# A two-layer interaction network on one core: tile 0 run like the other three tiles, instead of in partial groups that begin before its gather is complete

**Profile.** One profiled execution on the slowest core, in us unless ns is written; L12 is line 12 of the kernel. 1 busy time (PEld: TensorE's weight loads), 2 busy tenths in 40 slices (PEclk: granted clock), 3 DMA queues, 4 the chain that ended last, 5 costly groups with the idle time before them and its releaser, 6 DMA issues. The chain is left out here.

```text
span 456.9 us, 3876 instructions
## 1 busy us (share of the span) xinstructions
PE 250.0 (55%) x1272; PEld 176.7 (39%) x1272; DVE 205.6 (45%) x312; ACT 181.0 (40%) x287; POOL 150.1 (33%) x160
## 2 busy tenths in 40 slices
PE   2402521002002311023388869995999969999978
PEld 1101210001001100001245448773668748788767
DVE  1405510004000200101557558979799888877610
ACT  1205410001004010000476974667676756765632
POOL 5777777777777777740000000000000000000000
PEclk9999955555555555556578999998899989999999
DMA  6900000000000000000000000000000000000000
GB/s 210 357 7 7 7 7 7 7 7 7 7 7 7 9 7 7 7 4 0 0 0 0 1 0 2 1 1 0 0 2 1 0 1 2 0 1 1 1 1 0
DMA packets 7867, 7.89 MB, mean 17 GB/s; under 512 B 4061, under 2 KB 6685, under 8 KB 7720
## 3 DMA queue, kind: packets, MB, share of 16 engines
q1 hardware_dynamic: 2856, 6.36, 3.8%
q0 software_dynamic: 4992, 1.29, 2.7%
HBM read 7.64 MB, written 0.00 MB: 17 GB/s over the span
## 5 line engine op out<-in xcount | busy, mean ns | idle before, releaser
L342 POOL DMA_INDIRECT emb<-in_tbl,ids x156 | 149.9, 961 | 50.0 <-issue 47.3
L550 DVE TENSOR_TENSOR pairs<-bank,left 128x512 f32<-128x512 f32 (+1 forms) x112 | 77.1, 690 | 134.6 <-remote 81.1
L705 PE MATMUL bank<-parts_t,sel_first 117*128 117x512 bf16 (+1 forms) x56 | 25.2, 524 | 112.9 <-issue 82.9
L372 ACT COPY left<-bank 128x512 f32<-128x512 f32 x40 | 23.4, 586 | 129.6 <-remote 98.9
L381 ACT CAST pairs_hi<-pairs 128x512 fp32r<-128x512 f32 (+1 forms) x104 | 65.0, 626 | 24.2 <-DVE pairs L550 21.5
L563 DVE TENSOR_TENSOR pairs_lo<-pairs,pairs_hi 128x512 fp32r<-128x512 f32 x88 | 60.1, 683 | 2.3 <-ACT pairs_hi L381 1.8
L705 PEld LDWEIGHTS bank<-parts_t,sel_first 117*128 117x128 bf16 (+1 forms) x56 | 4.9, 109 | 132.2 <-issue 99.4
L395 ACT COPY z_sb<-bank 128x320 f32<-128x320 f32 x64 | 44.7, 724 | 22.0 <-PE bank L758 21.6
L536 DVE COPY parts_t<-bank 117x1024 bf16<-117x1024 bf16 x6 | 26.6, 4428 | 50.0 <-issue 41.2
L768 PEld LDWEIGHTS bank<-z_sb,w 128*128 128x128 f32 x312 | 43.5, 201 | 6.7 <-ACT z_sb L395 2.0
L758 PE MATMUL bank<-diag,x_sb 128*128 128x320 f32 x128 | 44.4, 441 | 2.9 <-ACT z_sb L395 2.5
(11 more groups left out here) (73 smaller groups left out, 271.1 us busy)
## 6 DMA issues: line engine op xcount, KB each, us to landing
emb<-in_tbl,ids POOLq DMA_INDIRECT x156
w<-in_w SPq DMA_DIRECT2D x1, 2496.0 KB
wt<-in_wt SPq DMA_DIRECT2D x2, 512.0 KB
w0f<-in_w0f SPq DMA_DIRECT2D x1, 448.0 KB
w0f_mirror<-in_w0f_mirror SPq DMA_DIRECT2D x1, 448.0 KB
w<-in_w SPq DMA_DIRECT2D x1, 448.0 KB
w_mirror<-in_w_mirror SPq DMA_DIRECT2D x1, 448.0 KB
sel_first<-in_sel_first SPq DMA_DIRECT2D x1, 409.5 KB
```

The costliest lines, as they stand in the source:

```text
L342: nc.gpsimd.indirect_dma_start(out=emb[:, t, f * D:(f + 1) * D], out_offset=None, in_=A[f"tbl_{f}"], in_offset=bass.IndirectOffsetOnAxis(a ...
L550: nc.vector.tensor_tensor(pairs[n % PRING][0:r, :], sel_bank("right", n)[0:r, :], left[l % 2][0:r, :], ALU.mult).then_inc(s_pairs, 1)
L705: nc.tensor.matmul(ps_sel[s % AHEAD][0:rows, :], pick, parts_t[p % 2][:, g * GB:(g + 1) * GB, :].rearrange("r b d -> r (b d)"), start=True ...
```

**Timings so far.**

| What | Before |
|---|---|
| Time, median of 3 | 311.8 us (310.38 to 311.81) |
| Span of the profiled execution | 456.9 us |
| TensorE matmul busy | 250.0 us (55%) |
| VectorE busy | 205.6 us (45%) |
| ScalarE busy | 181.0 us (40%) |
| GpSimd busy | 150.1 us (33%) |
| Mean granted TensorE clock | 0.791 |

**Task.**

```python
# 39 tables of 16 columns, 512 rows of ids
e = jnp.stack([tbl_0[ids[:, 0]], ..., tbl_38[ids[:, 38]]], axis=1)    # [512, 39, 16]

def _cin(inputs, weights):            # weights: W0 (1521, 128), W1 (39*128, 128)
    X0 = inputs
    Xi = inputs
    res = []
    for W in weights:
        mi = Xi.shape[1]
        z = jnp.einsum('bmd,bnd->bdmn', X0, Xi)
        z = z.reshape(z.shape[0], z.shape[1], M0 * mi)
        Xi = jnp.einsum('bdp,po->bod', z, W)
        res.append(Xi)
    res = jnp.concatenate(res, axis=1)
    return jnp.sum(res, axis=-1)

z = _cin(e, [L0_rec_W0, L0_rec_W1])                                   # [512, 256]
h = jnp.concatenate([z, dense_ctx], axis=1)
h = jnp.maximum(h @ W_top1 + b_top1, 0.0)
h = jnp.maximum(h @ W_top2 + b_top2, 0.0)
y = h @ W_top3                                                        # [512, 1]
```

**Change tried.** Tile 0 is run like the others: its 39 fields are gathered, prepared once, and its four groups run one after the other, seven steps each, with the shared pair order, the shared weights and one left selection per group. The partial preparations after 23 and 32 fields, the block-by-block steps of tile 0, the constants `sel_first`, `w0f` and `w0f_mirror` with their splitting, and the separate stage between tile 0 and tile 1 are gone. Tile 0's interactions run inside the following group's steps, tile 1 is prepared inside groups 2 and 3, and tile 0's whole second layer runs inside tile 1's steps.

```diff
@@ -47,56 +47,25 @@
 AHEAD = 3
 
 SELS = KT + 1
-FIRSTS = (23, 32)
-KT_SPAN = 2
-SPAN = KT_SPAN * GROUPS
-STEPS_FIRST = len(FIRSTS) * SPAN
-STEPS0 = KT * GROUPS
-assert all(f * (f + 1) // 2 >= (i + 1) * KT_SPAN * P for i, f in enumerate(FIRSTS))
-
-SPLIT_HI, SPLIT_MID, TRANSPOSE, TAKE_T0, TAKE_T1 = 2, 4, 3, 5, 7
-PLAIN_EVERY = 6
 PLAIN_EARLY = (1, 3)
-L2_FIRST = 17
 GS = TILES * GROUPS
 M1, M2 = H1 // P, H2 // P
 
...
-def prep_part(p):
-
-    edges = (0,) + FIRSTS + (NF,)
-    return (0, edges[p], edges[p + 1]) if p <= len(FIRSTS) else (p - len(FIRSTS), 0, NF)
-
...
 def step(n):
 
-    return (n % GROUPS, n // GROUPS) if n < STEPS0 else divmod(n, KT)
-
-
-def steps_of(q):
-
-    return STEPS0 - GROUPS + q + 1 if q < GROUPS else (q + 1) * KT
+    return divmod(n, KT)
 
 
 def plain(n):
 
-
     q, k = step(n)
-    if k == KT - 1:
-        return False
-    return n % PLAIN_EVERY == PLAIN_EVERY - 1 if q < GROUPS else early(q) and k in PLAIN_EARLY
+    return early(q) and k in PLAIN_EARLY
...
-
-def left_of(n):
-    return n if n < STEPS0 else STEPS0 + n // KT - GROUPS
-
-
-def left_from(l):
-
-    return l if l < STEPS0 else (l - STEPS0 + GROUPS) * KT
-
...
-SELECTIONS = [entry for n in range(GS * KT)
-              for entry in ([("left", left_of(n))] if left_from(left_of(n)) == n else []) + [("right", n)]]
+SELECTIONS = [entry for q in range(GS)
+              for entry in [("left", q)] + [("right", q * KT + k) for k in range(KT)]]
...
 def layer2_part(n):
 
-
-    if n < STEPS0:
+    t, i = n // (KT * GROUPS) - 1, n % (KT * GROUPS)
+    if t < 0:
         return None
-    t, i = n // STEPS0 - 1, n % STEPS0
-    if t == 0:
-        m0, share = L2_FIRST + 2 * i, 2
-    else:
-        share = 2 if t < TILES - 2 else 3
-        m0 = (i - KT) * share
+    share = 2 if t < TILES - 2 else 3
+    m0 = (i - KT) * share
     return (t, m0, min(m0 + share, NF)) if 0 <= m0 < NF else None
 
 
...
 def early(q):
 
-    return q % GROUPS == GROUPS - 1 and GROUPS < q < GS - 1
+    return q % GROUPS == GROUPS - 1 and q < GS - 1
...
-            for p in range(PREPS):
-                t, f0, f1 = prep_part(p)
-                for f in range(f0, f1):
+            for t in range(TILES):
+                for f in range(NF):
                     nc.gpsimd.indirect_dma_start(
                         out=emb[:, t, f * D:(f + 1) * D], out_offset=None, in_=A[f"tbl_{f}"],
                         in_offset=bass.IndirectOffsetOnAxis(ap=ids[:, t, f:f + 1], axis=0),
-                    ).then_inc(s_gather[p], 16)
+                    ).then_inc(s_gather[t], 16)
 
         @block.scalar
...
             split_mid(0)
             take_parts_t1(0)
             take_left(0)
-            for n in range(STEPS0):
-                if n < STEPS_FIRST:
-                    p, i = n // SPAN + 1, n % SPAN
-                    if i == SPLIT_HI:
-                        split_hi(p)
-                    if i == SPLIT_MID:
-                        split_mid(p)
-                    if i == TAKE_T1:
-                        take_parts_t1(p)
-                if n + 1 < STEPS0:
-                    take_left(n + 1)
-                first_parts(n + 1)
-            take_x1t(0)
-            take_x1t(1)
-            take_x1(0)
-            for q in range(GROUPS):
-                if q + 1 < GROUPS:
-                    take_x1(q + 1)
-                take_z(q, 0)
-                take_z(q, 1)
-                if q + 2 < GROUPS:
-                    take_x1t(q + 2)
-                if q == GROUPS - 2:
-                    split_hi(prep_of(1))
-                take_z(q, 2)
-                take_z(q, 3)
-                if q == GROUPS - 2:
-                    split_mid(prep_of(1))
-            take_parts_t1(prep_of(1))
-            take_left(STEPS0)
             act.wait_ge(s_wt, 16 * 4)
 
-            for q in range(GROUPS, GS):
+            for q in range(GS):
                 for k in range(KT):
                     n = q * KT + k
 
-                    first_parts(min(n + AHEAD, GS * KT))
+                    first_parts(min(n + AHEAD, STEPS))
                     if k == AHEAD and q < GS - 1:
-                        take_left(left_of(n - k + KT))
-                    if q > GROUPS:
+                        take_left(q + 1)
+                    if q > 0:
                         if k == 0:
                             take_x1t(q - 1)
                         if k == 1:
                             if early(q):
-                                take_parts_t1(prep_of((q + 1) // GROUPS))
+                                take_parts_t1((q + 1) // GROUPS)
                             take_x1(q - 1)
                         if k >= KT - SUB:
                             take_z(q - 1, k - (KT - SUB))
                     if early(q + 1) and k == KT - 3:
...
-            dve.wait_ge(s_w0, 16 * 4)
-            for n, (w, mirror, w_hi, w_lo) in enumerate([(w0f, w0f_mirror, w0f_hi, w0f_lo),
-                                                         (w0, w0_mirror, w0_hi, w0_lo)]):
-                nc.vector.tensor_tensor(w[:, :, :], w[:, :, :], mirror[:, :, :], ALU.add).then_inc(s_w0_sum, 1)
-                dve.wait_ge(s_w0_sum, n + 1)
-                nc.vector.tensor_copy(w_hi[:, :, :], w[:, :, :]).then_inc(s_w0_hi, 1)
-                dve.wait_ge(s_w0_hi, n + 1)
-                nc.vector.tensor_tensor(w_lo[:, 0:KT - 1, :], w[:, 0:KT - 1, :], w_hi[:, 0:KT - 1, :].bitcast(F32),
-                                        ALU.subtract).then_inc(s_w0_parts, 1)
-
-                nc.vector.tensor_tensor(w_hi[0:REM, KT - 1, :], w[0:REM, KT - 1, :],
-                                        w_hi[0:REM, KT - 1, :].bitcast(F32), ALU.subtract).then_inc(s_w0_parts, 1)
+            dve.wait_ge(s_w0, 16 * 2)
+            nc.vector.tensor_tensor(w0[:, :, :], w0[:, :, :], w0_mirror[:, :, :], ALU.add).then_inc(s_w0_sum, 1)
+            dve.wait_ge(s_w0_sum, 1)
+            nc.vector.tensor_copy(w0_hi[:, :, :], w0[:, :, :]).then_inc(s_w0_hi, 1)
+            dve.wait_ge(s_w0_hi, 1)
+            nc.vector.tensor_tensor(w0_lo[:, 0:KT - 1, :], w0[:, 0:KT - 1, :], w0_hi[:, 0:KT - 1, :].bitcast(F32),
+                                    ALU.subtract).then_inc(s_w0_parts, 1)
+
+            nc.vector.tensor_tensor(w0_hi[0:REM, KT - 1, :], w0[0:REM, KT - 1, :],
...
-            for n in range(STEPS0):
-                products(n + 1)
-                if n < STEPS_FIRST:
-                    p, i = n // SPAN + 1, n % SPAN
-                    if i == SPLIT_HI:
-                        split_rest(p)
-                    if i == SPLIT_MID:
-                        split_lo(p)
-                    if i == TAKE_T0:
-                        take_parts_t0(p)
-            for q in range(GROUPS):
-                for j in range(SUB):
-                    spread(q, j)
-            split_rest(prep_of(1))
-            split_lo(prep_of(1))
-            take_parts_t0(prep_of(1))
             dve.wait_ge(s_from_ctx, M1)
 
-            for q in range(GROUPS, GS):
+            for q in range(GS):
                 for k in range(KT):
...
             transpose_parts(0, 0)
             transpose_parts(0, 1)
-            pe.wait_ge(s_w0_parts, 4)
             pe.wait_ge(s_from_ctx, M1)
-            for n in range(STEPS0):
-                selections(picks(n))
-                layer1(n)
-                if n < STEPS_FIRST and n % SPAN in (TRANSPOSE, TRANSPOSE + 1):
-                    transpose_parts(n // SPAN + 1, n % SPAN - TRANSPOSE)
-            turn_x1(0)
-            for q in range(AHEAD):
-                turn_e(q)
-            for q in range(GROUPS):
-                if q + 1 < GROUPS:
-                    turn_x1(q + 1)
-                for j in range(SUB):
-                    interact(q, j)
-                if q + AHEAD < GROUPS:
-                    turn_e(q + AHEAD)
+            selections(AHEAD)
+            pe.wait_ge(s_w0_parts, 2)
             pe.wait_ge(s_w1, 16)
-            transpose_parts(prep_of(1), 0)
-            transpose_parts(prep_of(1), 1)
-            layer2(0, 0, L2_FIRST // 3)
-            selections(SELECTIONS.index(("left", STEPS0)) + AHEAD)
-            layer2(0, L2_FIRST // 3, L2_FIRST)
             pe.wait_ge(s_wt, 16 * 4)
 
-            for q in range(GROUPS, GS):
+            for q in range(GS):
                 for k in range(KT):
                     n = q * KT + k
-                    if q > GROUPS and k == early(q):
+                    if q > 0 and k == early(q):
                         turn_e(q - 1)
                     selections(picks(n))
                     layer1(n)
                     if early(q) and k == 0:
-                        transpose_parts(prep_of((q + 1) // GROUPS), 0)
-                        transpose_parts(prep_of((q + 1) // GROUPS), 1)
-                    if q > GROUPS:
+                        transpose_parts((q + 1) // GROUPS, 0)
+                        transpose_parts((q + 1) // GROUPS, 1)
+                    if q > 0:
                         if k == 1:
```

(174 more changed lines are left out.)

26 lines of the change are left out of this document (1 added, 25 removed).

**After the run.** The edit cost 1.1% of the run time.

| What | Before | After |
|---|---|---|
| Time, median of 4 | 311.44 us (310.38 to 311.81) | 314.87 us (314.05 to 315.00) |
| Ratio after to before | | 1.011, 95% interval 1.0081 to 1.0140 |
| Span of the profiled execution | 456.9 us | 313.1 us |
| TensorE matmul busy | 250.0 us | 226.1 us |
| VectorE busy | 205.6 us | 192.5 us |

A forecast was written before the change was run, and what follows sets the result against it. The kernel was taken to start behind the gathers, then run at its steps' pace. Sums gave 303 us before and 303 to 307 after; with 311.8 measured before, 9 us longer, it predicted 314 us, range 303 to 325.

The forecast's parts named there:

- The first step comes 20 us later: Tile 0's start: with all 39 fields needed instead of 23, its first step moves from about 46 to about 66 us.
- The pipeline's gain is eaten by the wait for tile 1: Tile 0's groups would reach tile 1 at about 112 us, but its last gather, issued at about 101, gives 121 to 123.
- Tile 1's start: Estimated at 122 us before the change and 121 to 123 us after, with 180 us from there to the end either way.
- The terms for before (46, 31, 18.5 and 27.6): Tile 0 before: first step 46, sixteen steps with two preparations 31, last 12 steps 18.5, then 27.6 us to tile 1.
- The 9 us that were missing: Early part of the kernel before: measured 311.8 us against a sum of 303, so something there is 9 us longer.
- slower gathering: One reading of the 9 us: if gathering is slower, the change pays it again on tile 0 and tile 1.
- stalls in tile 0's partial stage: Other reading of the 9 us: stalls in the old tile 0 stage, which the wait for tile 1's gather absorbs.
- My strongest way to the other side: The 9 us are stalls in tile 0's partial stage, absorbed by the wait for tile 1's gather; ends at 304 us.
- "Up to 4 us" for the second layer in tile 1: Tile 1 carries all 39 fields of tile 0's second layer instead of 22, up to 4 us of TensorE work.

The follow-up runs named there:

- second trace of the kernel before: The kernel before, unchanged, traced again for a trace that agrees with its timed span; measured 311.44 us, span 309.3 us.

**Why the prediction was right.**

The forecast was 314 us with slower as the likeliest outcome; 314.9 us was measured, 1.1% slower.

**Main cause.** Tile 1 can't start before its own gathers have landed, at about 105 us in either form, so the faster form of tile 0 can win little time on tile 1's start; and the work that had run between tile 0 and tile 1, with tile 0's multilayer part behind it, now stands later and lengthens tiles 1 and 2 by more than that. The new form starts tile 0 20.2 us later and takes it from its first left factors to tile 1's first step in 61.8 instead of 84.3 us, 22.5 us less. 10 of these 61.8 us are idle: ScalarE waits from 95.5 to 105.4 us for tile 1's last gather. That leaves tile 1 starting 2.3 us earlier than before, while tiles 1 and 2 take 6.1 us more. 6.1 less 2.3 is the loss, 3.8 us in the traces and 3.4 us in the times. With 12 gathers of tile 1 replaced by early plain copies the new kernel took 303.2 us, 11.7 us less than with them, so the wait is what keeps it from being faster than the kernel before.

**The first step comes 20 us later: right.** Forecast about 66 instead of 46 us, from the gathers' pace. The first left factors stood at 65.3 us against 45.1 us. In the old form this costs its full price: with only the start of tile 0 delayed to that of the new kernel, the kernel before took 331.6 us, 20 us more.

**The pipeline's gain is eaten by the wait for tile 1: right.** With tile 0 ready 20 us earlier and tile 1's gathers in their old places, the new kernel took 313.5 us, 1.4 us less than without; the wait grew from 10.0 to 28.8 us. The gather of tile 1, not tile 0's start, sets tile 1's start.

**Tile 1's start: the size was off on both sides.** I put it at 122 us before and at 121 to 123 us after, so no difference. The terms for before (46, 31, 18.5 and 27.6) add up to 123, and the sum of 303 us goes by that. The second trace of the kernel before has it at 129.4 us, the trace after at 127.1 us. Before, the mis-sized term was the 31 us for the first sixteen of tile 0's 28 steps, with two further preparations in them: it measured 39.4 us. Each of the two preparations halts the steps for two evictions of 4.45 us, and between 60 and 85 us the mean granted clock was only 0.70. After, the last gather was issued at 103.2 us where I had put 101, it landed at 105.4 us, and 21.7 us passed from there to tile 1's first step, where I had counted 20.

**The 9 us that were missing: half right, and the rest luck.** The sum for the kernel before gave 303 us against 311.8 us measured, and I named two readings: slower gathering, or stalls in tile 0's partial stage. It was mostly the stage. The sixteen steps took 8.4 us more than I had put, and the other stretches 2 us less in all. The remaining 2 us are not in the span at all: the profiled span is 309.3 us where the measured time is 311.4 us, and I had added up a span. Slower gathering cost the kernel before nothing at this point, since tile 1's preparation had no gather to wait for. My 314 us then comes to carrying the missing 9 us over to the other side, 305 and 9. The new kernel has no such stage. What filled the gap there were other things: tile 1's start 5 us later than forecast, tiles 1 and 2 longer by 6.1 instead of up to 4 us, and again 1.8 us outside the span. That they add up to nearly the same is luck. The mechanism, the wait for tile 1, was right; that 314 lies within 1 us of 314.9 is not to its credit. My strongest way to the other side named the right stage and concluded 304 us. What it missed is that the wait ended later than I had put it and that tiles 1 and 2 took more.

**"Up to 4 us" for the second layer in tile 1: the wrong term for part of it, and 6.1 us in all.** With the 17 fields of tile 0's second layer left out that the kernel before computes ahead of tile 1, the time was 2.0 us less, and the traces put about 2.5 us on these matmuls. The larger part was not in the sum. Tile 0's multilayer part follows its second layer and has moved with it, from tile 1's third group to tile 2's first. Where it was, TensorE had been busy for only 15.3 of 21.3 us, and that stretch, which now holds second-layer work instead, got just 1.6 us shorter. Where it went, TensorE had been busy for 9.4 of 9.8 us, and the group grew to 13.3 us, with TensorE busy throughout. Tile 1's first two groups, which now hold tile 0's last interactions and other parts of the second layer, took 1.9 us more, and the group of tile 3's preparation 0.8 us more at a lower clock. These parts are read from the traces; no run isolated them.

**The clock.** The windows of the kernel after (stretch, length, busy of TensorE, weight loads, VectorE, ScalarE, GpSimd, granted clock, DMA share, GB/s):

```profile
95.00:105.00 10.00, 2.17 (x9) 0.97 (x7) 0.76 (x2) 0.48 (x1) 7.56 (x9) 0.80 0.07 7
105.00:115.00 10.00, 3.95 (x19) 2.56 (x19) 8.28 (x8) 7.30 (x8) 7.87 (x8) 0.50 0.05 6
115.00:125.00 10.00, 8.84 (x30) 5.48 (x31) 7.18 (x12) 5.75 (x8) 7.56 (x9) 0.68 0.05 7
```

TensorE stood idle for 10.2 us up to 107.35 us. The granted clock fell within that time and is then 0.50, the level of 1.2 GHz. It is still 0.50 between 119 and 121 us and is back at 1.00, 2.4 GHz, between 122 and 123 us. The Trainium skill, "TensorE: Matmul & The Clock Gate", section "Part 1: The HAM clock gate", says that the array's clock falls to half its rate when the engine has been idle and rises again when it has been busy; this trace agrees. What the low clock costs can be read from the last six steps of tile 0, which are the same in four traces: 9.8 us at a mean clock of 0.84, 10.2 at 0.80, 10.8 at 0.75 and 11.1 at 0.73. The first and the third of these come from kernels with the same 10 us wait ahead of the steps, so the wait alone doesn't fix this cost. The four differ by 1.3 us, which is small beside the wait itself; what the steps take at the full clock, no trace shows.

**What to carry to other kernels.**

A stage fed by a serial producer has more than one deadline: before a faster but later-starting form replaces an early-starting one, compare not only when the first tile is ready but when the next one is, and end the sum at the later of the two. An early start was worth 20 us to the slow form of tile 0 and 1.4 us at most to the fast one. And where a stage between two tiles is removed, list all the work that ran in it and behind it, and look at how full TensorE is in the group where each piece ends up: 16 matmuls in a group with slack cost nothing, and 18 in a full one cost 2.4 us. Last, a gap between the sum and the measured time of the kernel before must not be carried over to the kernel after until the stage that holds it is known.

**What the runs showed of the hardware.**

The same program spanned 456.9 us in one profiled execution and 309.3 us in another, while its times agree within 0.5%. What the engines waited for in the long one, and whether the profiler caused it, stays open.

GpSimd's gathers slow down while the other engines work. GpSimd's timeline of the kernel after, two stretches of twelve gathers, the first before the first step and the second behind it:

```profile
38.01 0.94 POOL L262 DMA_INDIRECT emb<-in_tbl,ids  x1 [0.30 <-issue]
...
52.97 0.94 POOL L262 DMA_INDIRECT emb<-in_tbl,ids  x1 [0.30 <-issue]
...
69.23 0.94 POOL L262 DMA_INDIRECT emb<-in_tbl,ids  x1 [0.30 <-issue]
...
85.42 1.01 POOL L262 DMA_INDIRECT emb<-in_tbl,ids  x1 [0.30 <-issue]
```

Twelve gathers take 15.0 us in the first stretch, 1.25 us each, and 16.2 us in the last, 1.35 us each. All 156 are busy for 159.5 us here and for 149.9 us in the long profile, where VectorE was mostly idle. Single gathers show what slows them. One grew from 0.94 to 1.83 us under a subtraction of VectorE that reads two operands from SBUF (GpSimd and VectorE timelines of the kernel after):

```profile
106.90 1.83 POOL L262 DMA_INDIRECT emb<-in_tbl,ids  x1 [0.30 <-issue]
```

```profile
106.72 1.24 DVE L409 TENSOR_TENSOR rest<-emb,parts 128x624 f32<-128x624 f32 x1 [10.92 <-ACT parts L273]
```

It ended 0.77 us after the subtraction. This is no single coincidence. Two other gathers of this trace started during such a subtraction, 0.25 and 0.57 us into it; they took 1.73 and 1.45 us and ended 0.78 and 0.77 us after it. In the six other traces, 15 of 16 gathers that started during such a subtraction ended 0.76 to 0.79 us after it; the sixteenth, started 0.04 us into it, took its usual 0.94 us. So a gather held up in this way ends as if all but some 0.17 us of its 0.94 us were still ahead of it when the subtraction ends. The Trainium skill, "GPSIMD Engine Reference", section "Specifications", lists GpSimd's SBUF interfaces as shared with VectorE, with contention for VectorE instructions that have two SBUF inputs; the traces agree with that, but no run varied VectorE's work alone. Where such delays fall ahead of tile 1's last gather, as the one at 55.5 us does, they lie on the path, since that gather sets tile 1's start.
